# Layer 1 of a two-layer graph network: float adjacency tiles of 112 rows, the classes in the other 16 rows of the transposing matmul, and an unrolled program

## The diff under test

Layer 1 goes through the adjacency in 45 tiles of 112 rows. The float32 rows are loaded as they are by SyncE's queue, in two halves of 2500 columns into four slots; partitions 112 to 127 of each slot hold the transposed classes for good. The upper 16 bits of each float (every second 16-bit element) are the stationary operand of a matmul whose moving operand `rx` has an identity in its first 112 rows and the classes divided by 128 in its last 16. So one matmul gives the transposed block plus 1/128 where the classes agree; ScalarE stores it times 128 as a byte, VectorE subtracts 128 and clamps at 0 for the sums of layer 1, and once a tile masks the bytes down to 0 or 2 for layer 2. Eight column tiles make one unit (896 columns), five units a tile, five tiles a batch, after which the norm and the projection follow. The loops over groups are unrolled in both layers; x + 0.1 h0 is made by GpSimd, x after layer 1 goes through HBM, and groups are 500 columns wide where they were 512. All rows of h are made ahead of the first unit.

```diff
+        def blocks(n):
+            return ps[:, 2 * (n % 2):2 * (n % 2) + 2, 0:4 * R]      # R = 112
...
+            for tau in range(TILES):                                # SyncE
+                n = R if tau < TILES - 1 else LAST
+                for half in range(2):
+                    load = 2 * tau + half
+                    if load >= 4:
+                        sp.wait_ge(slot_free, load - 3)
+                    sp.dma_start(slot[0:n, load % 4, :],
+                                 adj[tau * R:tau * R + n, half * HALFW:(half + 1) * HALFW]
+                                 ).then_inc(adj_in[load % 4], 16)
-                pool.dma_start(abuf[:, i % SLOTS], rows(adj, g * GR, N, i * GR, GR)
-                               ).then_inc(adj_in[i % SLOTS], 16)
...
-                for t in range(T):                                  # TensorE
-                    last = nc.tensor.transpose(bT[k % 2][:, t * P:(t + 1) * P],
-                                               abuf[:, i % SLOTS, t, c:c + P], identb[:])
-                nc.tensor.matmul(bY[k % 2], yt[0:C, k * P:(k + 1) * P], yt[0:C, dsn(g * GW, GW)],
-                                 start=True, stop=True).then_inc(blk_y, 1)
+            def fill(n):
+                for i in range(UK):                                 # UK = 8
...
+                    last = nc.tensor.matmul(blocks(n)[:, i // 4, (i % 4) * R:(i % 4 + 1) * R],
+                                            adj16[:, s, c:c + P, 1], rx[:, tau // BT % 2, col:col + R],
+                                            start=True, stop=True)
+            def add(n):
...
+                pe.wait_ge(g_set, n + 1)
+                for i in range(UK):
+                    k = u * UK + i
+                    last = nc.tensor.matmul(acc(tau), gbuf[:, n % 3, i * R:(i + 1) * R], hm[:, k, 0:2 * F + 1],
+                                            start=(k == 0), stop=(k == NT - 1))
+            for n in range(ALL + 2):                                # ALL = 225
+                b, v = divmod(n, PER)
+                if n < ALL:
+                    fill(n)
+                if b and v == 19:
+                    transpose_h(b - 1)
+                if b and v == 21:
+                    project(b - 1)
+                if n >= 2:
+                    add(n - 2)
...
-                    nc.scalar.activation(mask[:, dsn(g % HALF, 1), k, :].rearrange("p s c -> p (s c)"),
-                                         bT[k % 2], ACT.Copy, scale=2.0).then_inc(mask_set, 1)
+            def code(n):                                            # ScalarE
...
+                act.wait_ge(blk_t, n + 1)
+                nc.scalar.activation(
+                    cbuf[:, tau % 2, u * UW:(u + 1) * UW].rearrange("p (s c) -> p s c", s=2), blocks(n),
+                    ACT.Copy, scale=LABEL).then_inc(c_set, 1)
...
-                    nc.vector.scalar_tensor_tensor(gbuf[:, k % 4, :], m, 0.5, bY[k % 2],
-                                                   ALU.mult, ALU.mult).then_inc(g_set, 1)
+            def both(n):                                            # VectorE
...
+                nc.vector.tensor_scalar(gbuf[:, n % 3, :], cbuf[:, tau % 2, u * UW:(u + 1) * UW], -LABEL, 0.0,
+                                        ALU.add, ALU.max).then_inc(g_set, 1)
+            def clean(tau):
...
+                    last = nc.vector.tensor_scalar(dst, codes[:, :, (a - lo) // 4:(z - lo) // 4], 0x80808080, 6,
+                                                   ALU.bitwise_and, ALU.logical_shift_right)
...
+            for c in range(2, GROUPS):
+                rows_0(c)
+            for n in range(ALL):
+                b, v = divmod(n, PER)
+                both(n)
+                if n % UNITS == UNITS - 1:
+                    clean(n // UNITS)
+                if b:
+                    follow(b - 1, v)
...
-            turn(0, first=True)                                     # layer 2, TensorE; alike elsewhere
-            with pe.Fori(1, GROUPS) as q:
+            for q in range(GROUPS):
                 turn(q)
```

More of the change, by code:

```diff
@@ L50 @@
 NT = GROUPS * T
-GW = T * P
+GW = GR
 HALF = GROUPS // 2
-SLOTS = 5
+R = P - C
+TILES = -(-N // R)
+LAST = N - (TILES - 1) * R
+BT = 5
+BATCHES = TILES // BT
+BW = BT * R
+UK = 8
+UNITS = NT // UK
+UW = UK * R
+HALFW = N // 2
+ALL = TILES * UNITS
+PER = BT * UNITS
+LABEL = 128.0
 EPS = 1e-5
@@ L61, with j0, width, projected @@
 FIRST = 2 * T
-EARLY = NT - T
+EARLY = 32
 EARLY_PAIRS = 2
 TAIL = (range(0, T - 1), range(T - 1, T))
-NEG_ACT = (5,9,13)
+NEG_ACT = (5, 9, 13)
 F1 = F + 1
 TW = 2 * F1 + 1
-HT_STEPS, WH_STEPS = (26, 28), (30, 32)
+def j0(k):
+    return GR * (k // T) + ST * (k % T)
+def width(b):
+    return min(BW, N - b * BW)
+def projected(b):
+    hi = b * BW + width(b)
+    lo = b * BW
+    return [k for k in range(NT) if j0(k) + P <= hi and not (b and j0(k) + P <= lo)]
+def known(b):
+    return sum(len(projected(i)) for i in range(b + 1))
 def graph_layers(nc, x, adj, h0, y, w, a1, a2, out, spill, f1_dram):
+    x1_dram = nc.dram_tensor("x1_rows", (N, F), F32, kind="Internal").ap()
+    y_dram = nc.dram_tensor("y_cols", (C, TILES * R), BF16, kind="Internal").ap()
     with ExitStack() as ctx:
@@ L81, in graph_layers @@
         mask = sb("mask", [P, HALF, NT, GW], U8)
-        xs = sb("xs", [P, NT, F])
-        stage = sb("stage", [P, T * 2 * F1])
+        feat = sb("feat", [P, NT * TW])
+        slots = sb("slots", [P, 4 * HALFW])
+        cbuf = sb("cbuf", [P, 2, NT * R], U8)
+        gbuf = sb("gbuf", [P, 3, UW], F16)
+        sums = sb("sums", [P, BT, 2 * F + 1])
+        x5 = sb("x5", [P, BT, F])
+        h5 = sb("h5", [P, BT, F])
+        hT = sb("hT", [P, P + BW])
+        rx = sb("rx", [P, 2, BW], BF16)
@@ L113, in graph_layers @@
[L113 to L123, removed]
@@ L179, in graph_layers @@
[L179 to L186, removed]
+        adj_in = [sem(f"adj_in{i}") for i in range(4)]
+        rx_in = [sem(f"rx_in{i}") for i in range(2)]
@@ L227, in _ @@
             sp.wait_ge(f1_out, 16)
-            for q in range(HALF - 1):
+            for q in range(3):
                 if q:
-                    sp.wait_ge(f1_in, q * 16)
+                    sp.wait_ge(f1_in, 32 * q)
                 load_f1(q)
@@ L234, in _ @@
             sp.wait_ge(f1_out, 32)
-            sp.wait_ge(f1_in, (HALF - 1) * 16)
-            load_f1(HALF - 1)
+            for q in range(3, HALF):
+                sp.wait_ge(f1_in, 32 * q)
+                load_f1(q)
+            sp.wait_ge(x1_out, x1_count(BATCHES - 1))
+            load_xr(0)
+            sp.wait_ge(xr_in, 16)
+            load_xr(1)
             for q in range(GROUPS):
@@ L308, in _, with spill_group @@
-            for i in range(SLOTS):
-                pool.wait_ge(blk_t, (GROUPS - 1) * NT + (i + 1) * T)
-                load(GROUPS - 1, i + SLOTS)
-            add_parts(GROUPS - 1)
+            def spill_group(g):
+                pool.wait_ge(clean_set, last_tile(g) + 1)
+                pool.dma_start(spill[g], mask[:, g].rearrange("p k c -> p (k c)")).then_inc(spilled, 16)
+            pool.wait_ge(yt_out, 16)
+            pool.wait_ge(rx_set, 1)
+            for b in range(2):
+                load_rx(b)
@@ new lines, in _ @@
+            for c in range(GROUPS):
+                low_h(c)
+            for b in range(BATCHES):
+                if b and b + 1 < BATCHES:
+                    pool.wait_ge(blk_t, PER * b)
+                    load_rx(b + 1)
+                if b:
+                    pool.wait_ge(x1_out, x1_count(b - 1))
+                    pool.wait_ge(ht_raw, b)
+                load_xh(b)
+                pool.wait_ge(xh_in, xh_count(b))
+                nc.gpsimd.tensor_scalar(h5[0:R], h5[0:R], 1.0 - MIX, None, ALU.mult).then_inc(h_scaled, 1)
+                pool.wait_ge(h_scaled, b + 1)
+                nc.gpsimd.tensor_tensor(x5[0:R], x5[0:R], h5[0:R], ALU.add).then_inc(xh_set, 1)
+                for t in range(BT):
+                    tau = b * BT + t
+                    pool.wait_ge(staged, tau + 1)
+                    nc.gpsimd.tensor_tensor(sums[0:R, t, 0:F], sums[0:R, t, 0:F], sums[0:R, t, F1:F1 + F],
+                                            ALU.add).then_inc(summed, 1)
+                    for g in range(HALF):
+                        if last_tile(g) == tau - 1:
+                            spill_group(g)
+                pool.wait_ge(x1_set, BT * (b + 1))
+                for ts, n, ap in batch_rows(x1_dram, b):
+                    pool.dma_start(ap, x5[0:n, ts, :]).then_inc(x1_out, 16)
+                if b < BATCHES - 1:
+                    pool.wait_ge(hs_set, b + 1)
+                    pool.wait_ge(wh_raw, known(b))
+                    nc.gpsimd.tensor_copy(hT[:, 0:P], hT[:, BW:BW + P]).then_inc(carried, 1)
@@ L417, in _ @@
-            pe.wait_ge(identb_set, 1)
-            pe.wait_ge(yt_set, GROUPS)
-            for k in range(2):
-                fill(0, k, True)
-                labels(0, k)
```

(269 more changed lines are left out.)

736 lines of the change are left out of this document (288 added, 448 removed).

## The program it belongs to

```python
# x, h0: 5000 x 128; adj: 5000 x 5000 of 0.0 and 1.0; y: 5000 x 16 one-hot classes; W: 128 x 128
h = relu(layernorm(x))
A = adj * (y @ y.T)                                  # layer 1: an edge counts within a class only
A = A / maximum(sum(abs(A), axis=1), 1e-12)
x = x + 0.9 * (A @ h) + 0.1 * h0

h = relu(layernorm(x))                               # layer 2: graph attention
Wh = h @ W; f1 = Wh @ a1; f2 = Wh @ a2
e = leaky_relu(f1 + f2.T, 0.2)
x = x + relu(softmax(where(adj > 0, e, -9e15), axis=-1) @ Wh)
```

## The kernel as it stood

| what | value |
|---|---|
| time, median of three runs | 905.36 us |
| span of the profiled execution | 911.2 us |
| busy over the span: TensorE, VectorE, ScalarE, GpSimd | 837.6, 752.8, 632.0, 111.2 us |
| TensorE busy in 0 to 30 us (prologue), 30 to 80 us (first group) | 12.31, 49.56 us |
| TensorE busy in 480 to 500, 500 to 520, 520 to 540, 540 to 560, 560 to 580 us (passage, first group of layer 2) | 10.95, 7.43, 15.50, 14.80, 17.67 us |
| VectorE's product of layer 1 (L849), 128x512, mean | 686 ns |
| VectorE's one-source pass (L897), 128x1024 bf16, mean | 414 ns |
| ScalarE's copy to the mask (L548), mean | 596 ns |
| read from HBM, written to HBM | 123.77 MB, 15.69 MB |
| instructions fetched by their two queues | 0.25 and 0.11 MB |

### One profiled run, no edit

How to read it: one execution, slowest core, us unless ns; L and a number is a source line. 1 busy time by engine, 2 the same in 40 slices (tenths; PEclk the granted TensorE clock), 3 DMA queues, 4 the chain that set the end, 5 groups by cost and what they waited for, 6 DMA issues and landing times. The chain is left out here.

```text
span 911.2 us, 21899 instructions
## 1 busy us (share of the span) xinstructions
PE 837.6 (92%) x6967; PEld 584.3 (64%) x6967; DVE 752.8 (83%) x1547; ACT 632.0 (69%) x968; POOL 111.2 (12%) x143
## 2 busy tenths in 40 slices
PE   3899999999999999999996477999999999999994
PEld 1455555555555555555553355888888888888883
DVE  6578777777777777777777699999999999999993
ACT  3566555555555555555553587999989889899893
POOL 2233121212121212121200221000000000000000
PEclk9589999999999999999998599999999999999997
DMA  9569989998989787878851002031230400000000
GB/s 208 83 91 215 153 203 149 205 150 204 150 204 150 118 122 117 121 117 123 120 75 36 23 2 98 31 127 40 87 127 0 165 19 0 11 10 1 11 0 23
DMA packets 77021, 88.62 MB, mean 97 GB/s; under 512 B 7824, under 2 KB 74432, under 8 KB 75712
## 3 DMA queue, kind: packets, MB, share of 16 engines
q0 software_dynamic: 52800, 51.21, 38.3%
q1 hardware_dynamic: 18576, 36.66, 12.1%
q10 hardware_dynamic: 5616, 0.39, 0.5%
HBM read 123.77 MB, written 15.69 MB: 153 GB/s over the span
## 5 line engine op out<-in xcount | busy, mean ns | idle before, releaser
L462 PE MATMUL ps<-arena 128*128 128x258 f16 x3200 | 363.2, 274 | 26.9 <-DVE arena L897 14.3
L849 DVE SCALAR_TENSOR_TENSOR arena<-mask,ps 128x512 f16<-128x512 f32 (+1 forms) x400 | 274.5, 686 | 115.6 <-PE ps L361 90.8
L548 ACT ACTIVATE mask<-ps 128x512 bf16 (+1 forms) x400 | 238.6, 596 | 183.6 <-PE ps L355 183.1
L462 PEld LDWEIGHTS ps<-arena 128*128 128x128 bf16 x3200 | 309.7, 97 | 80.3 <-issue 13.9
L884 DVE SCALAR_TENSOR_TENSOR arena<-arena,mask 128x512 bf16 (+1 forms) x400 | 287.0, 758 | 4.0 <-DVE arena L897 4.0
L372 PE MATMUL ps<-arena 128*128 128x257 f16 x1600 | 247.9, 278 | 4.1 <-DVE arena L849 2.8
L607 ACT ACTIVATE arena<-arena,const 128x1024 bf16<-128x1024 bf16 x200 | 219.0, 1147 | 21.9 <-DVE arena L884 18.8
L355 PE MATMUL ps<-identb,arena 128*128 128x128 bf16 x1600 | 161.4, 224 | 1.0 <-ACT mask L548 1.0
L361 PE MATMUL ps<-arena 16*128 (+1 forms) x400 | 156.6, 392 | 0.0
L372 PEld LDWEIGHTS ps<-arena 128*128 128x128 f16 x1600 | 143.1, 100 | 20.7 <-DVE arena L849 4.9
L355 PEld LDWEIGHTS ps<-identb,arena 128*128 128x128 bf16 x1600 | 92.6, 99 | 92.4 <-issue 81.6
(11 more groups left out here) (114 smaller groups left out, 306.6 us busy)
## 6 DMA issues: line engine op xcount, KB each, us to landing
arena<-in_adj_dram POOLq DMA_DIRECT2D x100, 500.0 KB, 5.4
mask_spill<-mask SPq DMA_DIRECT2D x5, 2560.0 KB, 9.0
mask<-mask_spill SPq DMA_DIRECT2D x5, 2560.0 KB, 9.4
xs<-in_x_dram SPq DMA_DIRECT2D x10, 256.0 KB, 6.6
arena<-in_L_gnn_h_dram SPq DMA_DIRECT2D x10, 256.0 KB, 6.8
arena<-f_row SPq DMA_DIRECT2D x10, 256.0 KB, 6.2
out_dram<-xs SPq DMA_DIRECT2D x10, 248.0 KB
mask<-in_L_gnn_y_dram ACTq DMA_DIRECT2D x4, 80.0 KB, 6.8
```

What stands on the lines that cost most here:

```text
L462: last = nc.tensor.matmul(acc_b[:, t, m, :], src[:, p % 4, j, t * P:(t + 1) * P], xm[:, k, m].rearrange("p h c -> p (h c)"), start=(k == 0 ...
L548: nc.scalar.activation(mask[:, dsn(g % HALF, 1), k, :].rearrange("p s c -> p (s c)"), bT[k % 2], ACT.Copy, scale=2.0).then_inc(mask_set, 1)
L849: nc.vector.scalar_tensor_tensor(gbuf[:, k % 4, :], m, 0.5, bY[k % 2], ALU.mult, ALU.mult).then_inc(g_set, 1)
```

## On the chip

Change in run time: +6.4%.

| | before | after |
|---|---|---|
| time, median of four runs | 904.93 us | 972.93 us |
| range of the runs | 902.4 to 905.81 us | 958.74 to 982.13 us |
| ratio of the times, 95% interval | | 1.0642, 1.0579 to 1.0706 |
| span of the profiled execution | 911.2 us | 974.5 us |

The change makes the kernel slower by 6.4%.

A forecast was written before the change was run, and what follows sets the result against it. Loads and TensorE were to come close in layer 1, its body about 335 us instead of 434: 905 - 99 + 12 is 818, with some load time hidden in the prologue, so 805 us, range 755 to 870.

The forecast's parts named there:

- with several loads in flight I expect 320 to 340 us: Layer 1's loads: 100 MB of floats reach SBUF in 320 to 340 us; 367 us at the mask reload's rate.
- The strongest way to slower: Layer 1: loads hold only 180 GB/s or program fetch lags; layer 555 us, kernel about 1,030 us; slower 0.07.
- slow fetching of the unrolled program: Layer 1: the long unrolled program is fetched too slowly beside the loads; layer 555 us, kernel about 1,030 us.
- TensorE's pace: Layer 1: a unit of eight transposing matmuls and eight sums takes 1.36 us, 225 units 306 us.
- The prologue: Before layer 1's first unit: all rows of h are made there instead of beside the first group, losing about 12 us.
- The passage between the layers stays: Between layer 1 and layer 2: the passage was forecast to stay as it was.
- layer 2 moves by a few microseconds: Layer 2: still a row of 3200 matmuls, its time moving by a few microseconds.

## Looking back

### Why the prediction was wrong

The forecast was 805 us, 11% faster; the kernel takes 972.93 us instead of 904.93. The main cause is the rate of the new loads: writing 112 partitions, they keep the 16 DMA engines full at 216 to 283 GB/s in the long windows of layer 1, and its sums take 471 us from first to last where they took 462 (455 to 462 us in three edited kernels with as many bytes). With the loads writing 128 partitions instead, although they brought 14% more bytes, the sums took 361.5 us and the kernel 862.6 us. A later first sum and a longer first group of layer 2, which the forecast did not see at their size, add to the loss.

- **The step that failed: "with several loads in flight I expect 320 to 340 us" for the 100 MB of floats.** Four of the 90 loads came ahead of the first sum; the other 86, 95.5 MB, came in the 471 us of the sums, at 203 GB/s. The price had been taken from the reload of the mask, 2560 KB in 9.4 us, which writes all 128 partitions, and was carried over to a transfer of 112 as if only bytes counted. (KB are 1024 bytes in that row, so it gives 359 us and not the 367 us of the forecast; that is small beside the miss.) Overlap was expected to make it better; but up to four loads in flight only shared engines that were full, and each landed after 18.1 us. A row of 10000 bytes takes a median of 674 ns in 112 partitions and 379 ns in 128; in 112 it takes 376 ns too while fewer than eight rows are on the way, and 680 ns while 16 or more are. Reading one contiguous block instead of separate rows changed next to nothing (669 ns, 965.9 us). So it is not the reading of HBM as such; that the rows meet where they are written is the likeliest, and not shown.
- **The strongest way to slower was the right one, at another rate.** It was priced at 180 GB/s, 555 us for layer 1 and 1,030 us in all, and slower was given 7% in all. There was a sign for more: the price of the loads rested on a single row, of another shape, and by that row itself (367 us) the loads already lay above TensorE's 306 us. The other half of that sentence, slow fetching of the unrolled program, did not show: with half of the bytes loaded the same unrolled program ran layer 1 at 1.28 us a unit, and the second to tenth groups of layer 2, unrolled, take 326.3 us against 329.1.
- **TensorE's pace was right.** 1.36 us were forecast for a unit; with half of the bytes loaded, the units follow every 1.28 us. The 225 units are then 288 us (forecast 306 us), and the sums take 328.5 us from first to last, because the transposes and the projection of the batch before and some waits stand between units. The forecast left these out on both sides: its 434 us for the 400 steps before stand against 462 us from first to last sum. So 328.5 us lies near its 335 us for the body by luck in part. ScalarE's copy of 896 columns takes 917 ns (forecast 1.04 us) and VectorE's pass 642 ns (0.6 us). Little of that gain shows while the loads pace.
- **The prologue was mis-sized:** about 12 us of loss were forecast, and the first sum starts 32.2 us later, at 59.7 us. With the rows of h made between the first units it starts at 43.9 us, so 15.8 us are the order of that work. The rest fits the classes' way, which no run took out alone: the first transposing matmul starts at 39.5 us, when the classes have come back from HBM, where the transposes before began at 22.8 us. How much of the earlier start reaches the end is not settled: with it the kernel took 964.5 us, within the spread of the runs.
- **"The passage between the layers stays" was right** (+0.9 us), **"layer 2 moves by a few microseconds" was not.** Its nine later groups gained 2.8 us, but its first group lost 23.9 us. The forecast looked only at the steady matmuls and did not read the new order of the feature preparation: ScalarE made the high parts behind its sign classes, and VectorE, whose results TensorE waits for there, waited for them, 20.4 us in all. With the high parts made first, that wait is 2.3 us, the group takes 58.7 us instead of 76.6 us, and the kernel 943.3 us.

The Trainium skill has a rule that bears on the loads, in "SBUF — State Buffer", "Door 1: The DMA port swizzle (why `[64,N]` ≈ `[32,N]`)": a DMA's bandwidth depends on how many of SBUF's 16 ports its partitions reach. By the table there partitions 0 to 111 still reach all 16, so this rule alone does not give the loss that was measured (261 against 415 GB/s). "DMA: Bandwidth & Descriptors", "The descriptor swizzle", adds that in a transfer to 128 partitions each engine writes a port of its own. The 376 to 379 ns at 128 partitions, however many rows are on the way, fit that. That engines meet at ports when 112 rows are shared out among them would fit the 680 ns with many rows on the way, but no run here shows which engine wrote which partition. Shown is that the loads are slow to 112 partitions and not to 128, and that in 112 the rows were slow only where many were on the way.

### What to carry to other kernels

Price a load from a transfer of the same shape, its partitions included, and look at the DMA share beside the GB/s: a share of 1.0 at a low rate says that the engines are full of slow packets, and here up to four loads in flight did not raise it. When a change takes work off the pacing engine, ask next what would pace it then, and how sure that price is; here a product of 0.3 us was taken off TensorE by giving up 16 partitions of every load, and the partitions were worth more. And where a helper for one group is rebuilt beside the main change, read the order in which the engines hand it on, since a wait of 2 us in each of nine turns is enough to lose 18 us.

### What the runs showed of the hardware that was not expected

- Loads to 112 instead of 128 partitions, with next to nothing else moving, ran at 261 instead of 415 GB/s, at a DMA share of 1.02 and 1.01; over the whole kernel a row of 10000 bytes took a median of 674 ns instead of 379 ns. With fewer than eight rows on the way it was 376 ns in both.
- With the queues full, small transfers are slow too: the 17.5 KB of classes for a batch took a median of 8.4 us to land, against 2.4 us with half of the bytes loaded, and the transposing matmuls waited for them 8 times, 33.7 us in all.
- Where TensorE waits so often, its granted clock falls: the mean over stretches of 100 us was 0.88 to 0.93 in layer 1 of the changed kernel, against 1.00 in the kernel before from 80 to 480 us and 0.98 to 1.00 with half the bytes. Of its two levels (1.2 and 2.4 GHz) it was at the lower one for a part of the time. This makes the loads' waits somewhat dearer: a matmul of the sums took a mean of 291 ns, against 275 with half the bytes.
